# The first FFN product in plain float32, and the stages ahead of it moved four steps earlier

## The diff under test

The float32r pairs of w1 and of the gathered rows become one plain float32 tile each; the first product is two plain float32 matmuls per step where it was six of float32r; the split of the weights at the start and the low-part subtraction of every chunk on VectorE are gone. All stages from the token load to the scatter (SC) stand four steps earlier; the dense output is issued two steps after its ZS in place of one, which makes its own move three steps.

```diff
-AT = dict(LT=-84.5, LTd=2, N1=-80, N1d=2, N1M=-64.5, NORM=-63, NORMd=1.1, SUM=-54, SE=-53.5,
-          CV=-50, N2=-48.5, CVd=2.5, LX=-57, N2M=-29.5, TK=-27, TKd=1.4, ZS=-27.5, ZSd=1.5, RANK=-15.8,
-          SC=-13.5, SCd=1.0)
+AT = dict(LT=-88.5, LTd=2, N1=-84, N1d=2, N1M=-68.5, NORM=-67, NORMd=1.1, SUM=-58, SE=-57.5,
+          CV=-54, N2=-52.5, CVd=2.5, LX=-61, N2M=-33.5, TK=-31, TKd=1.4, ZS=-31.5, ZSd=1.5, RANK=-19.8,
+          SC=-17.5, SCd=1.0)
...
         put("RL", f, SP=t - 4 if f == 0 else t - 5)
         put("XN", f, ACT=t - 2.5)
-        put("XT", f, PE=t - 1.5, ACT=t - 1.5, DVE=t - 1)
+        put("XT", f, PE=t - 1.5, ACT=t - 1.5)
...
-        put("DO", k, SP=t + 1)
+        put("DO", k, SP=t + 2)
...
-        w1_hi = sb("w1_hi", [P, HALVES, H], F32R)
-        w1_lo = sb("w1_lo", [P, HALVES, H], F32R)
+        w1 = sb("w1", [P, HALVES, H], F32)
...
-        xs_hi = [sb(f"xs_hi{r}", [P, HALVES, CHUNK], F32R) for r in range(2)]
-        xs_lo = [sb(f"xs_lo{r}", [P, HALVES, CHUNK], F32R) for r in range(2)]
+        xs = [sb(f"xs{r}", [P, HALVES, CHUNK], F32) for r in range(2)]
...
                 if h == 0:
-                    pe.wait_ge(s_xslo, 2 * FCHUNKS * p.b + 2 * f + 2)
+                    pe.wait_ge(s_xsb, 2 * FCHUNKS * p.b + 2 * f + 2)
                 if s >= 2 or -1 in p.offsets:
                     pe.wait_ge(s_g, STEPS * p.b + s - 1)
-                n = 0
                 for half in range(HALVES):
-                    for w, v in ((w1_hi, xs_hi), (w1_lo, xs_hi), (w1_hi, xs_lo)):
-                        m = nc.tensor.matmul(bank[:], w[:, half, h * P:(h + 1) * P], v[f % 2][:, half, :],
-                                             start=(n == 0), stop=(n == 5))
-                        n += 1
+                    m = nc.tensor.matmul(bank[:], w1[:, half, h * P:(h + 1) * P], xs[f % 2][:, half, :],
+                                         start=(half == 0), stop=(half == HALVES - 1))
...
                 elif kind == "XT":
                     for h in range(HALVES):
                         act.wait_ge(s_xs, 2 * FCHUNKS * b + 2 * k + h + 1)
-                        nc.scalar.copy(xs_hi[k % 2][:, h, :], p.bank(job, h)[:]).then_inc(s_xshi, 1)
+                        nc.scalar.copy(xs[k % 2][:, h, :], p.bank(job, h)[:]).then_inc(s_xsb, 1)
...
-                nc.vector.tensor_copy(w1_hi[:], w1_raw)
...
-                nc.vector.tensor_tensor(w1_lo[:], w1_raw, w1_hi[:].bitcast(F32), ALU.subtract)
...
-                elif kind == "XT":
-                    for h in range(HALVES):
-                        dve.wait_ge(s_xshi, 2 * FCHUNKS * b + 2 * k + h + 1)
-                        nc.vector.tensor_tensor(xs_lo[k % 2][:, h, :], p.bank(job, h)[:],
-                                                xs_hi[k % 2][:, h, :].bitcast(F32), ALU.subtract).then_inc(s_xslo, 1)
```

More of the change, by code:

```diff
@@ L253, in metaformer_kernel @@
         s_xs = sem("s_xs")
-        s_xshi = sem("s_xshi")
-        s_xslo = sem("s_xslo")
+        s_xsb = sem("s_xsb")
         s_h = sem("s_h")
@@ L336, in metaformer_kernel @@
         stage_area = T[1][:].rearrange("p j c -> p (j c)")
-        w1_raw = stage_area[:, 0:HALVES * H].rearrange("p (h m) -> p h m", h=HALVES)
         ones_sq = stage_area[:, 6 * H:6 * H + P]
@@ L355, in _ @@
                 sp.dma_start(dst, src).then_inc(s_const, DMA)
-            sp.dma_start(w1_raw, ffn_w1.rearrange("(h p) m -> p h m", p=P)).then_inc(s_wload, DMA)
+            sp.dma_start(w1[:], ffn_w1.rearrange("(h p) m -> p h m", p=P)).then_inc(s_wload, DMA)
             sp.dma_start(w2[:], ffn_w2.rearrange("(h p) m -> p h m", p=P)).then_inc(s_wload, DMA)
@@ L448, in _ @@
             pe.wait_ge(s_wsplit, 1)
+            pe.wait_ge(s_wload, 2 * DMA)
             for h in range(HALVES):
@@ L473, in bank_of @@
                     else:
-                        pe.wait_ge(s_xslo, 2 * FCHUNKS * b + 2 * k + i + 1)
+                        pe.wait_ge(s_xsb, 2 * FCHUNKS * b + 2 * k + i + 1)
                 return p.bank(job, h)
@@ L592, in second_product @@
                             pe.wait_ge(s_y, 2 * (FCHUNKS * b + f) - 1 + half)
+                        else:
+                            pe.wait_ge(s_wsplit, 2)
                         nc.tensor.matmul(y_ps[half][:], ones_r[:], b2_pair[:], start=True, stop=False,
@@ L708, in split_weights @@
             def split_weights():
-                dve.wait_ge(s_wload, 2 * DMA)
-                nc.vector.tensor_copy(w1_hi[:], w1_raw)
                 link(nc.vector.tensor_copy(b2_pair[:], b2_raw))
-                nc.vector.tensor_tensor(w1_lo[:], w1_raw, w1_hi[:].bitcast(F32), ALU.subtract)
                 link(nc.vector.tensor_tensor(b2_raw, b2_raw, b2_pair[:].bitcast(F32), ALU.subtract))
```

## The program it belongs to

```python
x = x + conv_branch(ln_over_channels(x))     # pooled, 2 small products, then max of two affine maps
t = tokens(x)                                # 4096 x 256
z = ln(t); w = z @ wr + br                   # router weight of each token
idx = top_k(w, 2048)[:2047]                  # the chosen tokens
y = gelu(z[idx] @ w1 + b1) @ w2 + b2         # 256 -> 1024 -> 256, float32
out = t + z;  out[idx] += y * w[idx]
```

## Baseline

| | |
|---|---|
| time, median of 3 | 4672.37 us (4669.22 to 4680.15) |
| profiled execution, its span | 4673.79 us, 4672.0 us |
| TensorE busy | 4377.3 us (94%), 27204 matmuls |
| VectorE, ScalarE, GpSimd busy | 2982.9 (64%), 2279.3 (49%), 1515.9 (32%) us |
| granted TensorE clock, mean | 0.972 |
| DMA | mean 132 GB/s |

### Its profile

How to read it: one execution, slowest core, us unless ns; L and a number is a source line. 1 busy time by engine, 2 the same in 40 slices (tenths; PEclk the granted TensorE clock), 3 DMA queues, 4 the chain that set the end, 5 groups by cost and what they waited for, 6 DMA issues and landing times.

```text
span 4672.0 us, 84243 instructions
## 1 busy us (share of the span) xinstructions
PE 4377.3 (94%) x27204; PEld 3656.7 (78%) x27204; DVE 2982.9 (64%) x8881; ACT 2279.3 (49%) x4162; POOL 1515.9 (32%) x1541
## 2 busy tenths in 40 slices
PE   3499999999999999999999999999999999999989
PEld 2388888788888887888888788888878887888877
DVE  5776666676666676666666666666666666666531
ACT  3355555455555455555455555455455455455422
POOL 0232243332243332243332243332233332233341
PEclk8699999999999999999999999999999999999999
DMA  4444333444333444333444343444333444333321
GB/s 132 136 143 144 126 130 125 142 152 144 126 128 128 141 152 145 126 129 126 141 153 147 123 136 124 137 154 152 123 127 127 136 156 150 124 132 122 101 91 37
DMA packets 436399, 615.43 MB, mean 132 GB/s; under 512 B 42704, under 2 KB 314770, under 8 KB 435884
## 3 DMA queue, kind: packets, MB, share of 16 engines
q1 hardware_dynamic: 362156, 473.69, 31.7%
q0 software_dynamic: 73728, 135.56, 8.0%
HBM read 339.41 MB, written 337.64 MB: 145 GB/s over the span
## 4 chain that ended last, share of the span: by engine, by line
PE 49%; POOL 18%; issue 17%; DVE 7%; DMA 5%; ACT 3%; POOLq 1%; SPq 0%; DVEq 0%; ACTq 0%
PE psum L595 20%; PE psum L580 18%; POOL x_table L422 17%; PE psum L455 5%; DMA rows<-x_table 3%; PE psum L494 2%; DMA x_table<-T,index 2%; DVE X L831 1%; PE psum L544 1%; ACT un L658 1%; ACT branch L651 1%; DVE y_out L922 1%; POOL out L434 1%; DVE xs_lo L909 1%; PE psum L593 1%
## 5 line engine op out<-in xcount | busy, mean ns | idle before, releaser
L595 PE MATMUL psum<-w,g 128*128 128x256 f32 x8192 | 1976.6, 382 | 0.0
L595 PEld LDWEIGHTS psum<-w,g 128*128 128x128 f32 x8192 | 1531.8, 190 | 243.0 <-issue 17.8
L672 ACT ACTIVATE g<-psum,fb 128x512 f32<-128x512 f32 x1024 | 701.9, 686 | 1605.6 <-PE psum L580 1602.4
L434 POOL DMA_INDIRECT out<-y_out,row_id x512 | 505.3, 987 | 2603.8 <-DVE y_out L922 2477.3
L422 POOL DMA_INDIRECT x_table<-T,index x1024 | 1009.5, 986 | 548.9 <-issue 548.9
L580 PE MATMUL psum<-xs_hi,w_hi 128*128 128x512 f32 x2048 | 953.4, 466 | 6.6 <-issue 6.6
L580 PE MATMUL psum<-xs_hi,w_lo 128*128 128x512 f32 x2048 | 812.2, 397 | 0.0
L580 PE MATMUL psum<-xs_lo,w_hi 128*128 128x512 f32 x2048 | 810.8, 396 | 0.0
L825 DVE SCALAR_TENSOR_TENSOR branch<-psum,coef,branch 128x512 f32<-128x512 f32 x512 | 364.0, 750 | 669.7 <-ACT branch L651 668.9
L634 ACT ACTIVATE T<-T,offset,rstd 128x256 f32<-128x256 f32 x1024 | 528.8, 593 | 0.0
L580 PEld LDWEIGHTS psum<-xs_hi,w_hi 128*128 128x128 f32 x2048 | 388.8, 190 | 102.6 <-issue 28.9
(11 more groups left out here) (117 smaller groups left out, 3548.7 us busy)
## 6 DMA issues: line engine op xcount, KB each, us to landing
T<-x_tokens SPq DMA_DIRECT2D x256, 512.0 KB, 5.2
X<-x SPq DMA_DIRECT2D x256, 512.0 KB, 4.5
out<-T SPq DMA_DIRECT2D x256, 512.0 KB, 3.4
rows<-x_table SPq DMA_DIRECT2D x128, 520.0 KB, 3.6
x_table<-T,index POOLq DMA_INDIRECT x1024
out<-y_out,row_id POOLq DMA_INDIRECT x512, 3.3
T<-ffn_w SPq DMA_DIRECT2D x1, 1024.0 KB, 5.1
w<-ffn_w SPq DMA_DIRECT2D x1, 1024.0 KB, 7.6
```

The lines of the kernel that those rows point to most:

```text
L434: pool.indirect_dma_start(out, IndirectOffsetOnAxis(ap=row_id[r][:, i:i + 1], axis=0), y_out[r][:, i, :], None, bounds_check=ROWS - 1, oob ...
L595: m = nc.tensor.matmul(y_ps[half][:, (i % 2) * C:(i % 2 + 1) * C], g[r][:, tokens(i, P)], w2[:, h, :], start=False, stop=(h == HB - 1), sk ...
L672: nc.scalar.activation(g[g_place(p.q, s)][:], bank[:], ACT.Gelu_apprx_tanh, bias=fb1[:, h:h + 1]).then_inc(s_g, 1)
```

## Forecast, written ahead of the run

TensorE was taken to bound the steady part: 4672 + 330 for the longer first product - 115 for the vanished wait = 4887 us, about 4.6% slower. It predicted 4885 us, range 4820 to 4970 us.

## Timing with the edit

The edit cost 2.4% of the run time.

| | before | after |
|---|---|---|
| time, median | 4673.19 us | 4787.78 us (4787.02 to 4787.91) |
| ratio, 95% interval | | 1.0243 (1.0225 to 1.0261) |
| profiled execution's span | 4672.0 us | 4785.8 us |
| TensorE busy | 4377.3 us (94%) | 4644.1 us (97%) |
| granted TensorE clock, mean | 0.972 | 0.987 |

The kernel became 2.4% slower, by 114.6 us, where 4.6% was forecast and 4820 us was the lower bound. The median before is taken over four runs here and over three in the first part, so the two differ by a microsecond.

A forecast was written before the change was run, and what follows sets the result against it.

The forecast's parts named there:

- 330 (product): First product on TensorE: plain float32 estimated at 1.72 us, growing 0.32 us a step, about 330 us over 1024 steps.
- 115 (wait): TensorE's once-a-period 3.6 us wait for ScalarE should vanish with scatters four steps earlier, giving back about 115 us.
- The strongest other side: First product: plain 512-column instruction takes only float32r's 0.233 us, saving 0.47 us a step, 4080 us; faster given 0.05.
- The allowance for ScalarE: Normalisation coinciding with the first chunk's rows on ScalarE may cost TensorE a microsecond in some periods; up to 30 us.

## Looking back

### Why the prediction was wrong

**The direction and its cause were right, the size was not.** The kernel was forecast at 4885 us (4820 to 4970), slower by 4.6%, since the first product in plain float32 costs TensorE more than in three float32r pieces. It took 4787.78 us, ratio 1.0243 (1.0225 to 1.0261). The main cause of the slowdown is that product: put in alone, with every stage at its old step, it gives 4793.96 us, ratio 1.0259 (1.0242 to 1.0276). Four plain instructions of 512 columns take 0.43 us each, 1.72 us a step, as estimated; the six of float32r took 1.49 to 1.59 us. The Trainium skill, FP8 and Floating Point Precision, section TensorE Precision Notes, gives true FP32 as four passes through the array. The trace comes near to that: one product of 512 columns takes 0.86 us in plain float32 and 0.23 us in float32r, a ratio of 3.7.

**The sum had four terms off, all to the same side.** It was 4672 + 330 (product) - 115 (wait) = 4887 us. The step that failed most is that the wait was priced by its length alone, with the lower clock behind it at nothing.

1. *The clock, not counted at all, about 60 us.* Behind 25 of the 30 waits of over 3 us in the kernel before, the granted clock was 0.50 (1.2 of 2.4 GHz) and came back only after some microseconds of work. Eight transposes took 1.53 to 1.71 us there where they take 0.87 us at full clock. Per period 3.8 us of TensorE's work ran so, at half pace a loss of 1.9 us, and the kernel after has no such stretch left in its steady part. The 60 us are an estimate from the traces, and one run checks the pace: with the gap filled by small matmuls, the rows as late as ever, the low stretches shrank from 119.5 to 23.9 us, TensorE's own work by 48 us, half as much, and the kernel went from 4671.59 to 4653.4 us, ratio 0.996 (0.9946 to 0.9975), though filling and idle time together had grown by 27 us. The Trainium skill, TensorE: Matmul & The Clock Gate, Part 1, says that the throttled state is the default and that activity lifts it. The trace agrees, with 0.50 right behind the idle time and 1.00 after work.
2. *Wait, 115 us forecast, 137 measured.* Only the wait for ScalarE's rows was counted, 3.6 us a period. TensorE's idle time was 4.51 us a period and is 0.23 us, since waits for VectorE's counts and its subtraction went too.
3. *Product, 330 us forecast, about 320 at equal clock.* TensorE's work grew by 8.14 us a period, and by 10.0 us when the 1.9 us of the clock are added back. (The rows of the products and bias alone grew by 9.12 us, 292 us over the run, but the first product before had itself run in part at the lower clock, and the transposes paid too, as follows.) The size came out nearly right, but by luck. The forecast split a clean step of 3.12 us into 1.40 us for six float32r and 1.72 us for eight plain instructions of 256 columns; the rows give 1.58 and 1.54 us. So in that step the first product grew by only 0.14 us, and the other 0.19 us came from the second product, whose code did not change: its eight instructions take 1.54 us to the next start if a float32r matmul follows and 1.73 us if transposes or other plain matmuls follow. In the kernel before, float32r follows directly in 14 of 32 steps, and only there is the 0.19 us lost. Elsewhere other groups lose: the first product grows more where it had taken 1.49 us, and eight transposes ahead of it take 0.87 us where they took 0.79 us.
4. *The start, 8.5 us, not counted.* The first product begins at 226.8 us in place of 235.3. With the plain product alone it begins at 230.2 us and with the stages moved alone at 227.9 us, so both parts bring it forward; by what path was not followed.

4672 + 320 - 137 - 60 - 8.5 = 4786.5 us, where 4787.78 us were measured.

**The move was credited with the gain, and it was not needed for it.** The forecast was that with scatters four steps earlier the wait should vanish. That is true of the kernel before: moved alone it takes 4564.34 us, ratio 0.977 (0.9753 to 0.9786). But the longer product removes the wait without the move, and with it the low clock. From the first output scatter, ahead of the table's scatters, to the rows' normalisation 53.7 us pass with the fast product and 54.0 us with the slow one, while TensorE's work in the stretch grows. With the plain product, moving the stages changes 4793.96 to 4787.78 us, too little to tell. One float32r matmul more per step in the kernel before, its sum thrown away, shows the same without any change of type: 7.3 us more work per period on TensorE cost 3.3 us per period and 115 us in all, and TensorE's wait for the rows fell from 36.2 to 7.7 us in ten periods. The two savings are one and the same, so the parts do not add: 106 us for the move alone and about 6 us for the move behind the product.

**The strongest other side** (a plain instruction of 512 columns takes as long as one of float32r, 4080 us) did not come about: 0.43 us against 0.23 us.

**The allowance for ScalarE**, up to 30 us for the normalisation falling together with the first chunk's rows, was not needed: TensorE has no wait for ScalarE left among its waits in 1500 to 2884 us.

What stays open: why VectorE pauses 3.1 us once in three periods, in the kernel with the move alone as in the one with both parts. It comes at the spacing of a loop that holds three periods, but no run took the loop apart.

### What to carry to other kernels

When the bounding engine waits once a round for work that takes a fixed time elsewhere, a longer operation first eats that wait: ask for every microsecond added whether it lies inside the stretch that the wait closes, and do not count a second change for removing the same wait. Measure the cost of an operation between its neighbours in all kinds of steps, since the eight second-product instructions took 1.54 us before one type and 1.73 us before another. And price a wait of TensorE with the low clock that follows it, not by its length alone: here 137 us of idle time had about 60 us of slow work behind it.

### What the runs showed of the hardware

- The start-to-start time of an unchanged group of plain float32 matmuls depends on the one that follows: 1.54 us for eight of 256 columns ahead of a float32r matmul, 1.73 us ahead of a plain one.
- The same holds for eight plain float32 transposes: 0.79 us ahead of a float32r matmul, 0.87 us ahead of a plain one.
- Forty-eight bf16 matmuls of 128 columns with their weight loads took 2.84 us, 59 ns each, at the full clock.
- At a granted clock of 0.50 the work goes at half pace: eight transposes took 1.53 to 1.71 us, and 95.6 us less in low stretches saved 48 us of TensorE's work.
- In one period of the kernel with the gap filled, the 48 small matmuls were followed by 2.48 us of idle time, and the granted clock behind it was 0.50; in another the idle time was 0.66 us, and the eight transposes behind it took 0.93 us.
- The indirect DMAs on GpSimd start 1.28 us apart for the most part in every kernel, and the 32 scatters of an image to the table took 41.4 to 45.9 us.
